# Fetching the routed rows of groups 1 to 3 by indirect DMA instead of by one-hot matmuls

### What does this kernel compute?

```
for g in range(4):
    q_tok = the 256 tokens with the largest logits  x2 @ w_qr[g]
    k_tok = the 128 tokens with the largest logits  x2 @ w_kvr[g]
    q  = x2[q_tok] @ w_q[g].T                    # 8 heads of 64
    k, v = split(x2[k_tok] @ w_kv[g].T)
    v  = v * sigmoid(kv logit)[k_tok]
    o  = softmax(q @ [k, null_k].T / 8) @ [v, null_v]
    out[q_tok] += (o @ w_out[g].T) * sigmoid(q logit)[q_tok]
out = out / (number of groups that took the token)   # null token if none did
```

### What does the change do?

GpSimd adds the two parts of `x2` again, puts the eight sigmoids behind each row and stores the rows, by token, in a DRAM scratch tensor. For groups 1 to 3 a one-hot in bf16 is multiplied with the token numbers (`indices`, on PE and on DVE); GpSimd fetches 3 times 128 rows of a group by indirect DMAs (`gather_rows`), and PE transposes them (`turn_rows`). The sigmoids come with the rows, so `route_scores` is left for group 0 alone. `p` and the rows to be stored share memory, as do the two parts of `x2` and the fetched rows. All ranks and the token numbers of groups 1 and 2 are made in or ahead of group 0; the scores of group 0 come ahead of its values. The one-hot of group 2 moves from GpSimd to VectorE. The three keep-warm matmuls are gone.

```diff
+        first_rows = sb("first_rows", [P, (G - 1) * 3 * RW], F32R)
+        x2_hi, x2_lo = (first_rows[:, k * NT * D:(k + 1) * NT * D].rearrange("p (t d) -> p t d", t=NT) for k in range(2))
+        sorted_rows = first_rows[:, :].bitcast(F32).rearrange("p (g c d) -> p g c d", g=G - 1, c=3)
...
+        by_token = nc.dram_tensor("by_token", (L, RW), F32).ap()
...
         def one_hot(engine, n):
-            if n:
-                engine.wait_ge(s["score_ps"], n)
+            to = hot_b if n else hot
+            if n > 1:
+                engine.wait_ge(s["index_ps"], n - 1)
...
         # GpSimd
+            def gather_rows(n):
+                if n == 1:
+                    pool.wait_ge(s["by_token"], 16)
+                pool.wait_ge(s["index_ready"], n)
+                need(pool, "sorted_rows", 48 * (n - 1))
+                for c in range(3):
+                    pool.indirect_dma_start(
+                        sorted_rows[:, n - 1, c, :], None, by_token,
+                        bass.IndirectOffsetOnAxis(ap=token_at[:, n - 1, c:c + 1], axis=0)).then_inc(s["sorted_rows"], 16)
...
+            pool.wait_ge(s["x2_lo"], 2)
+            pool.tensor_tensor(rows[:, :, 0:D], x2_hi[:, :, :].bitcast(F32), x2_lo[:, :, :].bitcast(F32), ALU.add)\
+                .then_inc(s["rows"], 1)
+            pool.wait_ge(s["gates_dve"], 1)
+            pool.tensor_copy(rows[:, :, D:RW], sig[:, :, :]).then_inc(s["rows"], 1)
+            pool.wait_ge(s["rows"], 3)
+            pool.dma_start(by_token.rearrange("(t p) d -> p t d", p=P), rows[:, :, :]).then_inc(s["by_token"], 16)
+            gather_rows(1)
             for n in range(G):
...
                 if n + 2 < G:
-                    one_hot(pool, n + 2)
+                    gather_rows(n + 2)
+                    if n == 0:
+                        one_hot(pool, 3)
                     output_weights(n + 2)
...
         # TensorE
+            def indices(n):
+                pe.wait_ge(s["hot"], 8 * (n + 1))
+                pe.wait_ge(s["place"], (4, 7, 8)[n - 1])
+                for c in range(3):
+                    for k in range(NT):
+                        last = pe.matmul(bank(7)[:, 8 + 2 * c:10 + 2 * c], hot_b[:, k, c * P:(c + 1) * P],
+                                         t["tok"][:, 2 * k:2 * k + 2], start=(k == 0), stop=(k == NT - 1))
+                last.then_inc(s["index_ps"], 1)
+
+            def turn_rows(n, d):
+                if d == 0:
+                    need(pe, "score_ready", 1)
+                    need(pe, "oT_lo", (n - 1) * 2)
+                    pe.wait_ge(s["sorted_rows"], 48 * n)
+                else:
+                    pe.wait_ge(s["v_ready"], n)
+                need(pe, "oq_lo", (n - 2) * 2 + d + 1)
+                for c in range(3):
+                    last = pe.transpose(bank(5 - d)[:, c * P:(c + 1) * P],
+                                        sorted_rows[:, n - 1, c, d * P:(d + 1) * P], ident)
+                last.then_inc(s["xg_ps"], 1)
...
             earlier_sums(2)
+            earlier_sums(3)
+            logit_row(4)
             query_proj(0)
-            earlier_sums(3)
+            indices(1)
             key_proj(0)
-            pe.wait_ge(s["compared"], NT * EARLY_RANKS)
-            keep_warm(3, 1)
             pe.wait_ge(s["gates_dve"], 2)
             for c in range(3):
-                route_scores(0, c)
-            logit_row(4)
-            value_proj(0)
+                route_scores(c)
             for n in range(G):
                 more = n + 1 < G
                 scores(n, 0)
                 scores(n, 1)
                 if n == 0:
-                    gather(n + 1, 0, 0)
-                    gather(n + 1, 0, 1)
+                    earlier_sums(4)
+                    logit_row(5)
+                    value_proj(0)
...
                 if n:
                     output(n - 1)
                 if n == 1:
-                    earlier_sums(7)
+                    indices(3)
                 scores(n, 2)
-                if n:
-                    gather(n + 1, 0, 0)
-                    gather(n + 1, 0, 1)
+                if n == 0:
+                    earlier_sums(5)
+                    logit_row(6)
+                else:
                     scatter(n - 1)
-                gather(n + 1, 1, 0)
-                gather(n + 1, 1, 1)
+                for d in range(ND):
+                    turn_rows(n + 1, d)
                 scores(n, 3)
                 query_proj(n + 1)
                 if n == 0:
-                    earlier_sums(4)
-                    logit_row(5)
+                    earlier_sums(6)
+                    logit_row(7)
                 to_keys(n, 0, 0)
                 to_keys(n, 0, 1)
+                if n == 0:
+                    indices(2)
                 key_proj(n + 1)
                 pe.wait_ge(s["qT_ready"], n * 2 + 4)
                 if n == 0:
-                    earlier_sums(5)
-                    logit_row(6)
+                    earlier_sums(7)
...
-                for c in range(3):
-                    route_scores(n + 1, c)
-                    if c < 2:
-                        to_keys(n, 1, c)
+                for c in range(2):
+                    to_keys(n, 1, c)
                 value_proj(n + 1)
                 place_row(n)
                 weigh(n)
-                if n == 0:
-                    earlier_sums(6)
-                    logit_row(7)
...
         # VectorE, order in group 0 after the change: maxima 0, 1, rank 4, compare 5, values 0,
         # maxima 2, rank 5, compare 6, maxima 3, rank 6, one_hot 2, turned 0, indices 2,
         # compare 7, rank 7, turned 1, values 1, one_hot_back 0, low_heads 0
```

More of the change, by code:

```diff
@@ L9 @@
 BF16 = mybir.dt.bfloat16
+U32 = mybir.dt.uint32
 ALU = mybir.AluOpType
@@ L33 @@
 NE = E // P
+RW = D + 2 * G
 PART_ROWS = (0, DH, 3 * DH)
@@ L67 @@
 CO_NORM, CO_FIRST = CO["cond"][1], CO["sel"][1]
-CR, CR_N = columns([("iota", NQ), ("part", 2), ("after", L), ("from_end", P), ("tile_ends", NT)])
+CR, CR_N = columns([("iota", NQ), ("part", 2), ("after", L), ("from_end", P), ("tile_ends", NT), ("tok", 2 * NT)])
 END_ROWS = 3
@@ L1038, in rotation_matrix @@
                 dve.wait_ge(t["routing_loaded"], 32)
-                for out, name in ((t["mask_b"], "after"), (t["from_end"], "from_end"), (t["tile_ends"], "tile_ends")):
+                for out, name in ((t["mask_b"], "after"), (t["from_end"], "from_end"), (t["tile_ends"], "tile_ends"),
+                                  (t["tok"], "tok")):
                     rows = out.shape[0]
@@ L1278, in phase_routed @@
         xg = sb("xg", [P, ND, W2])
-        score = sb("score", [P, 2, 4])
+        score = sb("score", [P, 4])
+        hot_b = sb("hot_b", [P, NT, W2], BF16)
+        token = sb("token", [P, G - 1, 3])
+        token_at = sb("token_at", [P, G - 1, 3], U32)
         qT = sb("qT", [P, NE, NQ])
         v = sb("v", [P, 2, E])
-        p = sb("p", [P, 2, FH, S1])
+        p_rows = sb("p", [P, 2 * FH * S1])
+        p = p_rows[:, :].rearrange("p (c h n) -> p c h n", c=2, h=FH)
+        rows = p_rows[:, 0:NT * RW].rearrange("p (t d) -> p t d", t=NT)
         pT = sb("pT", [P, FH, NQ])
@@ L1309, in phase_routed, with gate @@
         ident = const("ident")
+        by_token = nc.dram_tensor("by_token", (L, RW), F32).ap()
+        def gate(n, c):
+            if n == 0:
+                return score[:, c:c + 1]
+            col = D + n + G * (c // 2)
+            return sorted_rows[:, n - 1, c, col:col + 1]
         def wg(g, name, k):
@@ L1319, in phase_routed @@
         s = {n: ctx.enter_context(nc.semaphore("c_" + n)) for n in (
-            "raw1", "raw2", "raw3", "x2_ps", "x2_hi", "x2_lo", "null_keys",
+            "raw1", "raw2", "raw3", "x2_ps", "x2_hi", "x2_lo",
             "gates_act", "gates_dve", "row_ps", "compared", "link", "sums_ps", "place",
-            "place_ps", "null_out_ps", "null_out_ready", "null_v_loaded", "gate_zeros", "gate_t",
-            "hot", "xg_ps", "xg_ready", "score_ps", "score_ready", "q_ps", "k_ps", "v_ps", "qT_ready",
+            "place_ps", "null_out_ps", "null_out_ready", "null_v_loaded", "gate_t",
+            "rows", "by_token", "index_ps", "index_ready", "sorted_rows", "hot", "xg_ps", "xg_ready", "score_ps", "score_ready", "q_ps", "k_ps", "v_ps", "qT_ready",
             "kT_ready", "v_ready", "s_ps", "fneg_ready", "exp_done", "frec_link", "p_ready",
-            "pT_ps", "pT_ready", "gateT_ps", "gateT_ready", "o_ps", "oT_ready", "oT_lo", "wo_hi", "wo_lo", "out_ps", "oq_hi", "oq_lo",
+            "pT_ps", "pT_ready", "gateT_ps", "gateT_ready", "o_ps", "oT_ready", "oT_lo", "wo_parts", "out_ps", "oq_hi", "oq_lo",
             "hot_t", "sum_ps", "fin")}
@@ L1339, in one_hot @@
         def one_hot(engine, n):
-            if n:
-                engine.wait_ge(s["score_ps"], n)
+            to = hot_b if n else hot
+            if n > 1:
+                engine.wait_ge(s["index_ps"], n - 1)
             engine.wait_ge(s["place"], 2 * n + 2)
```

(98 more changed lines are left out.)

6 lines of the change are left out of this document (1 added, 5 removed).

### What does the profiler show before the change?

The page is one execution under the profiler, slowest core; times in us unless marked ns, Lnnn a source line. Parts: engine busy times, 40 slices in busy tenths (PEclk is TensorE's granted clock), DMA queues, the critical chain, the costliest instruction groups (busy, mean ns, idle before and its releaser), DMA issues. The chain is left out here.

```text
span 305.8 us, 4977 instructions; the slowest of 8 cores (301.0 to 305.8 us)
## 1 busy us (share of the span) xinstructions
PE 287.5 (94%) x1845; PEld 218.7 (72%) x1845; DVE 178.6 (58%) x447; ACT 143.3 (47%) x381; POOL 90.0 (29%) x68
## 2 busy tenths in 40 slices
PE   6599969999999999998999999999998999999994
PEld 5346745554555778887887987777895987987784
DVE  4738977777673575445479303752648725635573
ACT  2456776686783332222665501121731552552741
POOL 6335739300000160000055203600229246640200
PEclk9789998999999999999999998999999999999999
DMA  6972030000000390000000000991000000000002
GB/s 160 340 216 104 36 138 1 1 3 0 3 0 1 121 360 4 2 0 1 2 0 2 0 2 14 328 367 48 2 1 2 2 2 0 2 0 2 0 2 69
DMA packets 4855, 17.90 MB, mean 59 GB/s; under 512 B 464, under 2 KB 2256, under 8 KB 3936
## 3 DMA queue, kind: packets, MB, share of 16 engines
q1 hardware_dynamic: 4400, 14.44, 14.3%
q0 software_dynamic: 432, 3.15, 2.9%
HBM read 17.03 MB, written 0.52 MB: 57 GB/s over the span
## 5 line engine op out<-in xcount | busy, mean ns | idle before, releaser
L964 DVE TENSOR_REDUCE mtok<-ps 128x1 f32<-128x512 f32 x64 | 40.7, 685 | 10.9 <-PE ps L573 10.3
L385 ACT ACTIVATE p_t<-ps 128x512 f32<-128x512 f32 x64 | 34.1, 603 | 13.6 <-PE ps L599 13.5
L1382 POOL TENSOR_TENSOR p<-p,frec 128x1024 f32<-128x1024 f32 x7 | 13.3, 1897 | 55.6 <-DVE frec L1870 55.6
L1421 ACT ACTIVATE p<-ps,fneg 128x129 f32<-128x129 f32 x64 | 22.6, 376 | 11.0 <-DVE fneg L1862 11.0
L599 PE MATMUL ps<-stack_q,stack_k 128*128 128x512 f32 x64 | 25.4, 440 | 2.4 <-DMA stack_q<-mrow 2.1
L573 PE MATMUL ps<-stack_k,stack_q 128*128 128x512 f32 x64 | 25.3, 428 | 0.6 <-DVE mtok L964 0.3
L599 PEld LDWEIGHTS ps<-stack_q,stack_k 128*128 128x128 f32 x64 | 12.1, 195 | 14.2 <-ACT p_t L385 9.9
L1811 DVE SCALAR_TENSOR_TENSOR not_after<-ps,logits,mask_b 128x512 bf16<-128x512 f32 (+3 forms) x32 | 15.5, 543 | 5.3 <-PE ps L1509 5.3
L613 PE MATMUL ps<-p_t,va 128*32 128x512 f32 x128 | 17.0, 604 | 0.4 <-ACT p_t L385 0.3
L1539 PE MATMUL ps<-xg,raw 128*128 128x256 f32 (+1 forms) x96 | 17.0, 330 | 0.0
L573 PEld LDWEIGHTS ps<-stack_k,stack_q 128*128 128x128 f32 x64 | 12.4, 195 | 4.8 <-ACT stack_k L361 1.7
(11 more groups left out here) (286 smaller groups left out, 754.0 us busy)
## 6 DMA issues: line engine op xcount, KB each, us to landing
raw<-in_ws SPq DMA_DIRECT2D x3, 1536.0 KB, 16.2
mlp_raw<-in_wm POOLq DMA_DIRECT2D x3, 1024.0 KB, 5.2
wall<-in_wc SPq DMA_DIRECT2D x1, 2064.0 KB, 12.8
raw_first<-in_ws SPq DMA_DIRECT2D x3, 512.0 KB, 5.9
wa<-in_wa SPq DMA_DIRECT2D x2, 512.0 KB, 8.0
null_v<-in_nv SPq DMA_DIRECT2D x1, 1024.0 KB, 6.0
wb_raw<-in_wb SPq DMA_DIRECT2D x1, 896.0 KB, 9.8
x<-in_x SPq DMA_DIRECT2D x1, 512.0 KB, 4.8
```

The costliest lines, as they stand in the source:

```text
L385: act.activation(p_t[:, step % 2, j, :], bank(later_bank(u)), ACT.Exp, scale=0.25)\
L964: dve.tensor_reduce(mtok[:, c, column:column + 1], bank(u % 3), AX, ALU.max).then_inc(s["smax"], 1)
L1382: pool.tensor_tensor(p[:, c, :, 0:NK], p[:, c, :, 0:NK], frec[:, FH * c:FH * c + FH, None].to_broadcast([P, FH, NK]), ALU.mult).then_inc(s ...
L1421: act.activation(p[:, u // 2, h, :], bank(2 * (u % 2) + a % 2)[:, (a // 2) * S1:(a // 2 + 1) * S1], ACT.Exp, bias=fneg[:, c:c + 1], accum_ ...
```

### How fast was the old version?

| what | value |
|---|---|
| median of 3 runs | 308.39 us (307.87 to 309.15) |
| the profiled execution | 307.77 us |
| its span, slowest core (core 5) | 305.8 us |
| spans of the 8 cores | 301.0 to 305.8 us |
| PE busy over the span | 287.5 us (94%) |
| DVE / ACT / POOL busy | 178.6 / 143.3 / 90.0 us |
| PE busy, 213.4 to 240.3 us (group 0) | 25.70 of 26.90 us |
| PE busy, 240.3 to 263.4 us (most of group 1) | 23.10 of 23.10 us |
| DVE busy in the same two stretches | 19.02 and 10.66 us |

### What was predicted before the run?

The matrix engine was taken as nearly always busy from the first routed group on: 12.7 us of matmuls off, 3.5 us in, 9.2 us net, 2 us given back in group 0; 308.4 - 7.2 gives about 301 us, 297.5 to 306.5 at 8 in 10.

### Faster or slower?

Change in run time: -1.5%.

The changed kernel takes 303.87 us (median of 4 runs, 302.56 to 304.51) where the one before took 308.42 us (median of 4, 307.87 to 309.15), both timed together. The ratio is 0.985, 95% interval 0.981 to 0.989: 1.5% or 4.55 us faster. The profiled execution took 304.51 us, its span is 302.6 us, on core 0. On the chip of the experiments some of the timed executions were disturbed (the cores of one die ran longer, at a lower clock), so only two of those kernels have a ratio; the others are read from the stage lengths of their profiled executions.

A forecast was written before the change was run, and what follows sets the result against it.

The forecast's parts named there:

- PE's work: Groups 1 to 3: gather and score matmuls 12.0 us and keep-warm 0.69 us go, transposes and index matmuls 3.5 us come; net 9.2 us.
- six transposes: PE, each of groups 1 to 3: transposes in place of the gather matmuls, 0.65 us a group, 2.0 us in all.
- twelve index matmuls: PE, groups 1 to 3: at most 1.0 us a group; in bf16 estimated at half, 1.5 us in all.
- Groups 1 and 2 should show 3.4 us each: Groups 1 and 2: softmax chain still fits behind the projections, so about 3.4 us a group shows.
- Two us are given back in group 0, to VectorE: Group 0: a one-hot joins VectorE's comparisons of 1.90 us each, and PE's rank sums and indices wait; 2 us lost.
- the 7.2 us forecast: Whole kernel: the gain expected from the time before, 308.4 - 7.2, about 301 us.
- The rival: Group 1: three serial fetches of 5.2 us bring rows some 8 us late; about 314 us in all; slower given 0.09.
- GpSimd's one-hot: Within the rival: GpSimd starts the last one-hot after group 2's fetches, and PE waits another 5 us in group 1.

### Why was the prediction right in kind and too large in size?

The kernel became 4.55 us faster (303.87 after 308.42 us) mainly because PE, which bounds the middle of the routed part, lost the gather and score matmuls for groups 1 to 3: from the scores of one group to those of the next, group 1 takes 20.5 to 21.0 us after 23.7 us and group 2 19.7 after 23.1 us. With the same matmuls put back, without use, and the rows still fetched, the two took 24.5 and 23.8 us, and the kernel 1.024 times the time before.

- *PE's work: 12.7 us of matmuls taken away, 3.5 us put in, 9.2 us less.* It is of the right size and a little small. On the cores whose clock held over the whole routed part (three before, two after), PE was busy for 109.2 to 109.3 us from the first logit row to its last instruction, and 98.8 to 99.0 us after: 10.4 us less. What was put in fits: six transposes took 0.65 us, as forecast, and twelve index matmuls 0.29 us, less than the 0.5 us that I estimated. The rest of the difference wasn't traced.
- *Groups 1 and 2 should show 3.4 us each.* In the mean of the cores they show 3.0 and 3.4 us. In group 1 PE waits 0.8 to 0.9 us, and 0.5 us on the cores where its clock had just fallen, ahead of the first scatter matmuls; by the program these wait for group 3's token numbers, whose cast on VectorE ended 0.1 us before (core 2). The forecast had index matmuls on PE, but put VectorE's part of making the token numbers at nothing. No run took this wait away.
- *Two us are given back in group 0, to VectorE.* This is the term that was mis-sized and partly misnamed. On the cores whose clock held, PE's idle time in the routed part rose by 3.2 us, from 4.2 to 7.4 us; that these two cores still came out 7.1 us shorter, close to the 7.2 us forecast, is luck, as the forecast had the gain on PE too small by as much as the loss. The forecast leaves 0.4 us of gain for group 0 and the lead to it (from the first logit row on) together. The mean of the cores lost 0.1 us there, the core that gained most (core 2) won 2.3 us against itself before, and the core hit hardest (core 5) lost 2.7 us. Three things did it. VectorE, as forecast: on every core PE waits 0.83 us for group 2's one-hot and 1.68 us for the last comparison, 2.5 us in all, where it waited 0.85 us before; on two cores it waits 1.1 to 1.2 us more for an earlier comparison. The store of the rows, which had no term in my sum: it is issued while the weights of groups 1 to 3 are being loaded, takes 6.5 to 10.2 us, and on four cores PE then waits 1.3 to 1.6 us for the rows; with two of the weight loads held back it lands in 3.5 to 3.8 us and no core waits for rows. And TensorE's clock, which I hadn't thought of: it fell to its lower level in group 0 on five of eight cores. Cores 1 and 2 had rows in time and waited alike; on core 1 the clock fell and the stage took 24.16 us, on core 2 it held and the stage took 22.46 us, so a fall costs 1.7 us there. Of these, 0.45 us came back in group 1 (20.50 us on core 1, 20.95 us on core 2), where the wait for the token numbers was shorter.
- *The rival, fetches that land one after the other at 5.2 us each.* It didn't come true: a fetch lands in about 2.9 us, and GpSimd issues one each 1.3 us without waiting for the last. Nor did PE wait for GpSimd's one-hot. The lateness that the rival was after was there, but it sat in the store ahead of the fetches.

Of the clock the runs show this much: with one rank sum moved ahead of the query projection, PE no longer waited for the one-hot, so that only one of the two waits was left behind the projection, and the clock fell on none of eight cores, though four of them still waited for rows; the kernel was then 0.974 (0.967 to 0.982) of the time before, where the change alone has 0.985 (0.981 to 0.989). Which waits make it fall isn't settled: cores 1 and 2 had the same ones, 0.83 and 1.7 us. With the weight loads held back as well, 22.4 us were left of group 0 in the mean of the cores, with 2.3 to 3.4 us of it waits for comparisons.

Of the 7.2 us forecast, 6.4 us arrived in the routed part in the mean of the cores: 0.5 us are missing around group 0 and 0.4 us in group 1. The routed part began 1.65 us later in the profiled execution after the change, which leaves 4.8 us of the mean span; the slowest core, by which the time counts, gained 4.55 us in the medians. About 1 us of the late start goes with falls of the clock near 45 us, on three cores after and on one before; whether the change has a part in them is open.

### What carries over to other kernels?

Work moved from a busy matrix engine to the DMA queues pays by about the matmuls it takes away in the stages that are full, and that sum can be read from the rows before; what can't is the first use, where the detour has to be set up. Count there each step of the detour, the store as well as the fetch, and ask what else its queues carry at that moment. Where an engine's waits come to stand close together, look at the granted clock behind them: one fall cost 1.7 us of its stage here, as much as the longest wait. How much of such a loss reaches the end depends on the waits that follow. Between the first logit row and the first scores a fall made the way to the third logit row 4.7 to 4.8 us long instead of 3.1 us on three cores, and yet the whole way took 22.0 to 22.1 us on all eight, as PE then waited less for the first one-hot (0.34 us on core 0, 1.65 us on core 1, where the clock had held).

### What did the runs show of the hardware?

- A store of 528 KB from GpSimd's queue took 3.5 to 3.8 us from issue to landing with the last two weight loads held back, and 6.5 to 10.2 us with them in SyncE's queue. The Trainium skill's page "DMA: Bandwidth & Descriptors", section "Anatomy of one DMA — SWDGE (gpsimd) path", gives 2.0 us plus the bytes at 436 GB/s for such a transfer, 3.2 us as an estimate from that page; the measured 3.5 us is near it, and the 10.2 us isn't.
- An indirect fetch of 128 rows of 1056 bytes holds GpSimd for 0.95 to 1.06 us, with 0.3 us between two, and landed 2.7 to 4.0 us after its issue.
- TensorE's granted clock fell to its lower level after a stretch of 5.8 us in which PE was busy for 3.34 us, with no single wait over 1.7 us (core 0). In group 0 it fell on only five of the eight cores, which all run the same program; of two cores with the same waits ahead, 0.83 and 1.7 us, it fell on one.
